# A Fourier layer's mixed rows: stored to DRAM as 48 rows an image, and loaded from there

### What does this kernel compute?

```python
def _spectral_conv(x, w):
    x_ft = jnp.fft.rfft2(x, norm='ortho')
    out = jnp.einsum('bixy,ioxy->boxy', x_ft[:, :, :M1, :M2], w.astype(x_ft.dtype))   # M1 = M2 = 20
    out_ft = jnp.zeros((B, w.shape[1], H, W // 2 + 1), dtype=x_ft.dtype)
    out_ft = out_ft.at[:, :, :M1, :M2].set(out)
    return jnp.fft.irfft2(out_ft, s=(H, W), norm='ortho')
...
for sw, cw, cb in ((sw0, cw0, cb0), (sw1, cw1, cb1), (sw2, cw2, cb2), (sw3, cw3, cb3)):
    x1 = _spectral_conv(x, sw)
    x2 = jnp.einsum('bchw,oc->bohw', x, cw) + cb[None, :, None, None]
    x = _gelu(x1 + x2)
```

### Which lines change?

A tensor `m_dram` of 64 images x 48 rows x 640 values is added in DRAM. In each layer ScalarE's queue stores `mixed` to it, in four transfers: the two ODD ones (real and imaginary, 64 x 20 pieces of 1024 bytes each) in the middle of the mix, the two EVEN ones (64 x 20 pieces of 1536 bytes each) after it. Rows 40 to 47 of each image are zeros, written once at the start from a part of `mixed` that GpSimd clears. Images 0 to 5 load `tt` as before; images 6 to 63 wait for all four stores of the layer, and load 48 consecutive rows of `m_dram` to 48 partitions of `tt`, EVEN and ODD. The loads of the next layer's mix weights start at image 6 instead of image 4.

```diff
+        NEAR = 6
 ...
                 def load_tt(i, part, rows, n):
+                    if i >= NEAR:
+                        sp.wait_ge(st_m, 64 * (layer + 1))
+                        sp.dma_start(tt[i % 2][rows:rows + 48, 0:n],
+                                     m_dram[i, :, part.start * 128:part.stop * 128]).then_inc(ld_tt[i % 2], 16)
+                        return
                     sp.dma_start(tt[i % 2][rows:rows + 2 * MODES, 0:n],
                                  mixed[i:i + GI + 1:GI, :, part, :].rearrange("r k a c -> r k (a c)")).then_inc(ld_tt[i % 2], 16)
 ...
-                    if layer < LAST and 4 <= i < 4 + MIXS // 2:
-                        load_mix(i - 4)
+                    if layer < LAST and NEAR <= i < NEAR + MIXS // 2:
+                        load_mix(i - NEAR)
 ...
+            gp.memset(mixed[0:GI, 0:8, :, :], 0.0).then_inc(pads, 1)
 ...
                 if q == MIXS // WCH:
+                    act.wait_ge(pads, 1)
+                    act.dma_start(m_dram[:, 2 * MODES:48, :].rearrange("i k f -> i (k f)"),
+                                  mixed[0:GI, :, :, :].rearrange("i k a c -> i (k a c)")[:, 0:8 * KHH * 128]).then_inc(ld_const, 16)
 ...
+            def store_mixed(part):
+                for r in range(2):
+                    act.dma_start(m_dram[:, r * MODES:(r + 1) * MODES, part.start * 128:part.stop * 128],
+                                  mixed[r * GI:(r + 1) * GI, :, part, :].rearrange("i k a c -> i k (a c)")).then_inc(st_m, 16)
+
             def mix_evac(layer):
 ...
+                    if k == 13:
+                        after(act, act_mix, layer * 12 + 5)
+                        after(act, dve_mix, layer * 13 + 5)
+                        store_mixed(ODD)
+                after(act, act_mix, (layer + 1) * 12)
+                after(act, dve_mix, (layer + 1) * 13)
+                act.wait_ge(dve_cb, 2 + layer)
+                store_mixed(EVEN)
```

More of the change, by code:

```diff
@@ L82, in token_tower @@
 def token_tower(nc, x_rows, x_cols, dft, mix_w, conv_w, conv_b, first_w, fc0_w, fc0_spec, fc1_w, fc1_b, fc2_w, fc2_b,
-                x_dram, h_dram):
+                x_dram, m_dram, h_dram):
     f32 = mybir.dt.float32
@@ L160, in token_tower @@
         st_x = [sem(f"st_x{u}") for u in range(2)]
-        st_h = sem("st_h")
+        st_h, st_m, pads = sem("st_h"), sem("st_m"), sem("pads")
         zeroed, pe_turn, pe_comb, act_comb, dve_cb = sem("zeroed"), sem("pe_turn"), sem("pe_comb"), sem("act_comb"), sem("dve_cb")
@@ L178, in token_tower @@
         block = ctx.enter_context(nc.Block())
-        NCONST = 9
+        NCONST = 10
+        NEAR = 6
         FIRST, LAST = 0, LAYERS - 1
@@ L1321 @@
     x_dram = nc.dram_tensor("x_pixels", (IMAGES, 128, 1024), _mybir.dt.float32, kind="Internal").ap()
-    token_tower(nc, *args[:13], x_dram, h_dram)
+    m_dram = nc.dram_tensor("mixed_rows", (IMAGES, 48, KHH * 128), _mybir.dt.float32, kind="Internal").ap()
+    token_tower(nc, *args[:13], x_dram, m_dram, h_dram)
     attention_and_experts(nc, h_dram, *args[13:], out)
```

### What did one profiled run look like?

One profiled execution on the slowest core, in us unless ns is written; L12 is line 12 of the kernel. 1 busy time (PEld: TensorE's weight loads), 2 busy tenths in 40 slices (PEclk: granted clock), 3 DMA queues, 4 the chain that ended last, 5 costly groups with the idle time before them and its releaser, 6 DMA issues. The chain is left out here.

```text
span 1915.2 us, 99347 instructions
## 1 busy us (share of the span) xinstructions
PE 1685.8 (88%) x44176; PEld 991.8 (52%) x44176; DVE 1113.1 (58%) x1907; ACT 698.3 (36%) x903; POOL 90.8 (5%) x76
## 2 busy tenths in 40 slices
PE   8889999988999999889999999999999477777777
PEld 6766666675555555645555573333333254535353
DVE  5367777754777777467777753333333346464645
ACT  2223333322333333223232324555555234343434
POOL 0000000000000000000000000000000103040404
PEclk9899999989999999899999999999999768586858
DMA  7045545424777776267777623333333200000000
GB/s 229 16 145 168 168 164 171 161 102 139 264 257 258 264 260 236 85 229 257 255 255 257 245 104 112 122 121 122 122 121 117 63 1 12 0 11 0 5 0 5
DMA packets 123764, 269.26 MB, mean 141 GB/s; under 512 B 21149, under 2 KB 71902, under 8 KB 123550
## 3 DMA queue, kind: packets, MB, share of 16 engines
q1 hardware_dynamic: 93358, 159.84, 24.5%
q10 hardware_dynamic: 30320, 108.17, 16.4%
HBM read 138.99 MB, written 102.76 MB: 126 GB/s over the span
## 5 line engine op out<-in xcount | busy, mean ns | idle before, releaser
L518 ACT ACTIVATE b_buf<-ps 128x1024 f32<-128x1024 f32 x256 | 261.6, 1022 | 588.5 <-PE ps L399 588.5
L621 DVE STREAM_TRANSPOSE u_sb<-ps 128x1024 f32<-128x1024 f32 x256 | 312.6, 1221 | 153.3 <-PE ps L362 153.3
L639 DVE STREAM_TRANSPOSE y_sb<-ps 128x512 f32<-128x512 f32 x378 | 248.4, 696 | 252.6 <-PE ps L414 252.6
L399 PEld LDWEIGHTS ps<-consts,u_sb 64*64 64x64 f32 x16384 | 272.2, 136 | 125.9 <-issue 125.9
L399 PE MATMUL ps<-consts,u_sb 64*64 64x64 f32 x16384 | 298.3, 222 | 12.8 <-issue 6.4
L362 PE MATMUL ps<-tt,consts 64*64 64x256 f32 (+1 forms) x2048 | 221.7, 451 | 24.5 <-DMA tt<-mixed 15.8
L629 DVE STREAM_TRANSPOSE x_turned_g<-b_buf 128x512 f32<-128x512 f32 x384 | 242.3, 670 | 0.0
L388 PE MATMUL ps<-x_in,conv_sb 64*64 64x512 f32 x1536 | 208.7, 610 | 24.4 <-DMA x_in<-x_pixels 18.2
L414 PE MATMUL ps<-x_turned_g,consts 32*64 32x256 f32 x6144 | 220.1, 392 | 3.3 <-issue 1.6
L414 PEld LDWEIGHTS ps<-x_turned_g,consts 32*64 32x64 f32 x6144 | 116.4, 132 | 126.4 <-issue 107.7
L424 PEld LDWEIGHTS ps<-consts,y_sb 128*32 128x32 f32 x7560 | 88.8, 112 | 118.3 <-DVE y_sb L639 92.2
(11 more groups left out here) (145 smaller groups left out, 1354.4 us busy)
## 6 DMA issues: line engine op xcount, KB each, us to landing
x_pixels<-b_buf ACTq DMA_DIRECT2D x192, 512.0 KB, 5.8
x_in<-x_pixels SPq DMA_DIRECT2D x192, 512.0 KB, 8.4
mixw<-in_mix_w SPq DMA_DIRECT2D x150, 128.0 KB, 8.3
tt<-mixed SPq DMA_DIRECT2D x256, 60.0 KB
tt<-mixed SPq DMA_DIRECT2D x256, 40.0 KB
mixw<-in_mix_w ACTq DMA_DIRECT2D x10, 640.0 KB, 4.0
x_in<-in_x_cols SPq DMA_DIRECT2D x64, 64.0 KB, 3.6
x_a<-in_x_rows SPq DMA_DIRECT2D x16, 192.0 KB, 3.7
```

What stands on the lines that cost most here:

```text
L399: last = mm(x_ps[x * 64:(x + 1) * 64, y, t * 64:(t + 1) * 64], u_sb[y * 64:(y + 1) * 64, t * 128 + x * 64:t * 128 + (x + 1) * 64], inv_h[y ...
L518: act.activation(b_buf[u][:, :], x_f, ACT.Gelu).then_inc(act_b, 1)
L621: dve.transpose(u_sb[:, :].rearrange("p (x o b) -> p o x b", o=C, b=2), u_ps.rearrange("p k (n o q) -> p o (k n) q", o=C, q=4)).then_inc(d ...
L639: last = dve.transpose(y_to[:, :].rearrange("p (k c q) -> p c k q", c=C, q=4)[:, n * 16:(n + 1) * 16], ps[:, banks + 4 * n:banks + 2 + 4 * ...
```

### What were the times without the change?

| what | value |
|---|---|
| median of 3 runs | 1909.31 us |
| profiled execution, its own time | 1916.98 us |
| its span in the trace | 1915.2 us |
| TensorE busy (matmuls) | 1685.8 us, 88% |
| VectorE busy | 1113.1 us, 58% |
| ScalarE busy | 698.3 us, 36% |
| DMA, moved | 269.26 MB, mean 141 GB/s |
| image pass of layer 1, 435 to 740 us: TensorE busy | 280.03 of 305 us |
| the same stretch: DMA engines busy, moved | 69%, 243 GB/s |
| image pass of layer 2, 780 to 1120 us: DMA engines busy, moved | 68%, 237 GB/s |

### What was predicted before the run?

The prediction took TensorE as the bound, delayed in the two middle layers by late loads. From 1909.3 us it subtracted 20 us of gained waits and added 12 us of stalls: 1901 us, range 1882 to 1926 us.

### What happened to the run time?

The kernel now needs 2.0% more time.

| | before | after |
|---|---|---|
| median of 4 runs each | 1907.88 us | 1947.7 us |
| ratio, 95% interval | | 1.0204 (1.0163 to 1.0246) |
| profiled execution, its own time | 1916.98 us | 1952.29 us |
| span in the trace | 1915.2 us | 1950.5 us |

The change made the kernel 2% slower. Gain and price were both larger than the whole difference, so the trace has to be read by stage. The table takes three kinds of moments from the timelines: the first matmul of each mix, the first convolution after it, and the first load of the attention part; what lies between is a mix or an image pass. Differences were taken before rounding.

The account below looks back on a forecast made before the run.

Parts of the forecast that it names:

- the 34 us of named waits: Middle layers: TensorE's waits for pixels (18.2 us) and mixed rows (15.8 us), the most to win; 20 us taken as gained.
- 48 rows share out evenly among 16 engines, 40 cannot.: Image loads after the first six: DMA engines with the larger share land late; even sharing should make both waits fall.
- The rate of the stores: Stores of mixed rows: 344 GB/s for all engines; ODD at least 7.6 us, EVEN 11.4, estimated 15 to 18 when sharing.
- The way to the other side that I had named as the strongest: Stores in small pieces run at half rate, first pixel stores land 12 us or more late; about 1935 us; slower: 0.23.
- The stall of the first images: Layer starts: image 2's GELU waits for image 0's pixel store behind EVEN stores; 3, 4, 4 and 1 us, 12 us.
- ODD stores during the mix were thought free: In each mix: ODD stores start at 432 us and are through when the mix ends at 442.7, at no counted cost.
- Padding and clearing at the start are hidden.: Kernel start: padding and clearing of the zero rows was claimed to add no time.
- The wait for the stores before image 6 costs nothing: Before image 6's load: waiting for the stores should cost nothing, as that load isn't issued before about 463 us.

### Why was the prediction wrong?

I predicted 1901 us (1882 to 1926), a gain of 20 us against a price of 12. The kernel took 1947.7 us against 1907.88 before, because the stores cost far more than the better loads give: with the stores alone (all images loading from SBUF as before) it took 2001.92 us, 88 us more than the 1913.93 us beside it; with the loads alone (no stores, rows of equal size from another DRAM tensor) it took 1857.96 us, 56 us less. That difference, +88 - 56 = +32 us, accounts for most of the measured +40 us; the delays of the first images, added over the four layers, were 55 us with both in place and 50 us with the stores alone.

**The gain was taken as at most the 34 us of named waits, and 20 us of it counted.** It was 56 us. The middle layers of the kernel before are paced by two overloaded DMA engines: an image took 4.92 and 5.02 us there, and takes 4.42 us with the loads spread. The waits listed for TensorE were short (0.2 and 0.4 us on average, 84 and 38 times) and are no upper bound of what such pacing costs: the step of an image has to be compared with what it would be. The list doesn't hold all of it. In a steady step (from 640.55 to 645.47 us) it names 0.19 us in front of the convolution; another 0.23 us, in front of the weight loads of the inverse transform, stands in no row of it, and neither of the two is there with the loads alone.

**"48 rows share out evenly among 16 engines, 40 cannot."** This reason was wrong. With 48 rows from two SBUF partitions instead of 40 the kernel took 1961.3 us and an image 5.34 us. What counts is the outermost dimension of both sides of the transfer: with 48 rows of DRAM as one group of 48 it took 1857.96 us, and with the same bytes as two groups of 24 it took 1962.99 us, 5.34 us an image again. The kernel before reads two partitions, so its source has an outermost dimension of 2, whatever the rows are, and two engines carry the transfer: 2 events of its semaphore follow the data, and at most 2 of its 1536-byte packets were in flight at once between 850 and 1080 us. If it is always the same two, the pieces of one image, rows, pixels and mix weights, keep them busy for an estimated 5.1 us, from packet times of that trace, and the other 14 for 2.9 us. The Trainium skill, page DMA: Bandwidth & Descriptors, section Why a DMA increments its semaphore by 16 and not by 1, says that the number of engines is the largest up to 16 that divides the slowest dimension of both sides; that is 2 for both slow forms, and the events agree. Staging in DRAM helped because its layout, 48 consecutive rows, gives the load a long outermost dimension. The same came without DRAM: with each load from SBUF cut into two of 20 rows, over half of the images of the middle layers took 4.42 to 4.45 us, though SyncE's issuing then took the gain back (1915.82 us).

**The rate of the stores.** I took 344 GB/s for all engines, from pixel stores in pieces of 4 KB, and 15 to 18 us for the EVEN stores. The ODD stores, in pieces of 1 KB, show their own rate in the 20 us from 455 to 475 us (packets, MB, share of 16 engines):

```profile
q10 hardware_dynamic: 2592, 2.62, 57.3%
```

That is 0.573 x 16 x 20 us = 183 us of engine time for 2.62 MB, or 14.3 GB/s an engine and 229 GB/s for 16: two thirds of what I used. The ODD stores alone need 11.4 us instead of 7.6. The EVEN stores, which I had put at 15 to 18 us, took 29 us in layer 1, from the first issue at 477.58 to the start of the last packet at 506.54, since they share the engines with the loads and pixel stores. The way to the other side that I had named as the strongest, small pieces at half the rate, had this mechanism, and gave 1935 us.

**The stall of the first images was right in mechanism and too small.** I had 3, 4, 4 and 1 us, since only the pixel store behind the EVEN stores was counted. ScalarE waited 13.8 us in layer 1 for that store, where I had 4. The eighth GELU of a layer comes 10.8, 17.1, 15.3 and 12.0 us later after the mix than before, in layers 0 to 3. The missing parts are the lower store rate, the loads of images 1 to 5, which still come from SBUF on two engines while those are full of stores (late by up to 9.62 us), and TensorE's granted clock, which fell to 0.74 in the mean behind the mix of layer 1 as TensorE idled between images, where it had been 0.93. How much each of them adds was not measured apart.

**ODD stores during the mix were thought free, and they were not.** The four mixes took 29.2 us more, and a pause of 4.4 to 5.0 us stands in each of them with no wait named. With the ODD stores issued behind the mix instead, the mixes fell back by 26.9 us and have no such pause. In the mix of layer 1 TensorE's weight loads stop at the same two places in both kernels, behind 618 of them and behind 128 more, which with their 128 matmuls are 256 instructions: for 0.29 and 0.30 us in the kernel before, for 0.42 and 4.68 us after. What is late is the next block of instructions. The queue of kind "instruction" moves 66 packets with 1.08 MB, 16 KB each. In the mix of layer 1 they start 3.5 to 3.9 us apart in the kernel before; in the kernel after, while the ODD stores fill the engines, one starts 8.2 us behind the last, and TensorE goes on 1.3 us after it has landed, as it does in the other three mixes. Behind the pause of layer 1 the granted clock was 0.51, and the last 54 matmuls of the mix took 59 ns each instead of 30. The Trainium skill, page Runtime: NRT & Kernel Launch, section Instruction fetch mechanics, says that an engine's instructions are refilled in blocks of 16 KiB, 256 instructions, by a DMA queue of its sequencer; the size of the packets and the 256 instructions between the two stops agree. No run slowed a fetch by itself.

Moving the ODD stores behind the mix won nothing in all (1954.43 us), for another reason: ScalarE was busy issuing the four stores for 18.9 us in layer 1 and one pixel store for 10.0 us, its GELUs came late (96.3 us of such idle time over the whole kernel), and TensorE waited for them.

**"Padding and clearing at the start are hidden."** They cost about 10 us: the first mix began at 72.7 us instead of 62.3, and at 74.1 and 71.5 us in two other runs with that store. The store of the zero rows held up ScalarE's next DMA issues (3.08 and 2.46 us instead of 0.45 and 0.55), TensorE waited 6.66 us for ScalarE, and then ran its next group in 3.01 us instead of 1.60. Starts of other runs without that store lay between 58.4 and 67.2 us, so the size is uncertain by a few us.

**The wait for the stores before image 6 costs nothing** held: SyncE's waits before those loads are for TensorE's use of the buffer, none for the stores.

### What carries over to other kernels?

Look at the outermost dimension of both sides of a transfer before looking at its number of rows or bytes: a source of two partitions put each load on 2 of 16 DMA engines, and TensorE waited for these two, and a layout with 48 rows outermost was worth 56 us of 1914. Price a staging copy by the rate of its own piece size (1 KB pieces: 229 GB/s, 4 KB pieces: 344 GB/s) and by everything that stands behind it, which here is the next pixel stores in the same queue, the loads of the first images, the issuing engine itself, and the instruction fetch of unrolled code. To move such a copy to another moment only moved its price (1947.7 and 1954.43 us), and to split the transfer instead shifted the bound to the engine that issues (1915.82 us).

### What did the runs show of the hardware that was not expected?

- A transfer with an outermost source dimension of 2 was carried by 2 DMA engines, by its semaphore events; with 48 it was 16, and with 20 it was 10. Transfers of the first kind paced the middle layers at 4.92 to 5.02 us an image with 40 rows and 5.34 us with 48, from SBUF and from DRAM alike; with 48 outermost it was 4.42 us.
- TensorE stopped for 4.4 to 5.0 us in the unrolled code of each mix while stores filled the DMA engines, until 1.3 us after the next 16 KB of instructions had landed; without stores the same 800 matmuls ran through in 23.6 us.
- A DMA issue can block the engine that makes it: four store issues in a row took 18.9 us of ScalarE's time, and one pixel store issue 10.03 us instead of 0.34. The wait of TensorE that follows stands in the profile as "issue", with no engine named.
- An issue on SyncE took 522 ns for 40 rows from two partitions (2 engines), 742 ns for 20 rows from one, and 336 ns for 48 rows from DRAM, in the median.
